# Attention of layer 1: the values and a block of ones share one product, and the halves meet by a shuffle before the division

## The chip, the cores and the metric

The program runs on one core of a Trainium2 chip. The metric is device time in microseconds (us) for one execution of the whole program, with inputs and outputs in the chip's memory.

## What is computed

Eight sequences of 256 positions and 512 features pass through two layers. Each layer is layer norm with a modulation (shift and scale from a small projection of `c`), an attention-like part, a gated residual, then the same again with a feed-forward part. Layer 0 has a state-space scan in place of attention. The diff touches the attention of layer 1 alone, cut to what matters:

```python
x = L0_attn_x                                   # (8, 256, 512)
...
h = _layernorm(x, axis=-1) * (1 + ca) + sa
x = x + ga * _L1_attn_ref(h, wq, wk, wv, wo)

def _L1_attn_ref(x, wq, wk, wv, wo):
    n_head = 32
    h = C // n_head                             # 16 features a head
    q, k, v = (proj(w) for w in (wq, wk, wv))
    q, k = _apply_rope(q, sin, cos), _apply_rope(k, sin, cos)
    scores = jnp.einsum('bnth,bnsh->bnts', q, k) * (1.0 / math.sqrt(h))
    scores = jnp.where(causal, scores, -jnp.inf)
    attn = jax.nn.softmax(scores, axis=-1)
    out = jnp.einsum('bnts,bnsh->bnth', attn, v)
    return jnp.einsum('btc,dc->btd', out.transpose(0, 2, 1, 3).reshape(B, T, C), wo)
```

## The kernel before

The program has three stages in a row: a prologue with the modulation, layer 0, and layer 1 (`layer1`), which takes roughly the last 720 us. Layer 1 loops over the 8 batches; `body(b, p, n, nn, part)` writes out the order of one iteration by hand, the same list for every engine, and each engine's `part(step, b, i)` issues what it has in a step. In an iteration the attention of batch b runs together with the feed-forward part of the batch before (p) and with the queries and keys of the next one (n). Engines meet at counting semaphores: `S(name, per)` makes a signal that rises `per` times a batch; `wait(eng, signal, b, k)` waits for its k-th rise in batch b and `before(...)` for that of the batch before. An engine takes its instructions strictly in the order written.

The attention has two passes. The first (steps `score` 0 to 15, one per pair of head groups) forms masked scores in the PSUM tensor `bank` and takes row maxima on VectorE. The second (steps `weigh` and `values`, units u = 0 to 7) forms the scores again, transposed and with the maximum subtracted (L1497, L1537, L1540), ScalarE takes exponentials of two pairs a unit into `PT` (L1385), and `values(b, u)` multiplies `PT` with the values `V` (L1559). `bank` has room for two pairs, so the mask product that opens a pair waits for the exponential of the pair two before.

`V` keeps 48 columns for two heads of a group: the 16 of the even head, 16 of zeros, the 16 of the odd head. With columns 0 to 31 as weights an even unit gets [numerator | 0] on 32 output partitions, with columns 16 to 47 an odd unit gets [0 | numerator], and both add up in the same place. The row sums are formed in the same way with `heads` = [ones | zeros | ones] as weights. Numerators stand in the PSUM tensor `pv`, row sums in `tp`, and each unit therefore has four groups of four products (for two halves `s` of the positions, numerator and sum); the four products of a group write four different strips of 32 partitions.

A step `divide` i (0 to 3) needs units 2i and 2i + 1. VectorE takes the reciprocal of the sums (L1439) and multiplies with the numerators (L1441), ScalarE casts the result to its high part `ath` (L1389), GpSimd subtracts to get the low part `atl` (in `low`, L1310). Divisions 0, 1 and 2 stand in the order after `weigh` of units 3, 5 and 7, division 3 after the last `values`. Value products 4 and 6 wait for divisions 0 and 1 (`half == 0 and k >= 2`), since they reuse the same banks. After division 3 the next batch's iteration opens with `score` 0 and 1, then `v` 0, whose projection into `pv` waits for all divisions of the batch before. The projection with `wo` (`proj`, step of p) comes later and waits for the low parts; for the last batch it comes at once, in `end`. `stack` is the DMA work that brings the next batch's queries and keys, in two halves; `score` 0 waits for the first.

## Time and profile before

| | us |
|---|---|
| median of 3 runs | 1682.19 |
| lowest and highest | 1681.79, 1689.19 |
| the profiled execution's own time | 1680.04 |
| its span, first to last instruction | 1678.3 |
| TensorE busy | 1363.6 |
| VectorE busy | 1137.9 |
| ScalarE busy | 719.4 |
| GpSimd busy | 271.7 |

The mean granted TensorE clock was 0.908 of full speed. Engines are PE (TensorE matmul), PEld (its weight loads), DVE (VectorE), ACT (ScalarE), POOL (GpSimd), SP (the queue that issues DMAs). Every row of a timeline has its start from the span's beginning, how long it took, engine, line, operation, what it writes and reads, shape and count (instructions alike that follow each other are merged), and in brackets the idle time of the engine ahead of it with what ended it.

### The profile page before, as it was taken

The numbers are of one execution on the slowest core, as the hardware profiler recorded it, in microseconds if no ns is written. First come the engines' busy times: TensorE is split into PE (matmuls) and PEld (weight loads), VectorE is DVE, ScalarE is ACT, GpSimd is POOL, SyncE is SP. The second block draws the span as 40 slices with busy tenths as digits, with TensorE's granted clock in tenths as the row PEclk, the third lists the DMA queues.
The fourth block names the chain that finished last, engine by engine and source line by source line (L and its number), as shares of the span: only waits on it lengthen the run. The fifth ranks groups of instructions, "written<-read, shape, count | busy, mean of one in ns | idle before, by whom it ended". The sixth has DMA issues, their size and how long they took to land. (4 is left out here: it accounts for less than half of the span.)

```text
span 1678.3 us, 23850 instructions
## 1 busy us (share of the span) xinstructions
PE 1363.6 (81%) x9154; PEld 1020.3 (61%) x9154; DVE 1137.9 (68%) x1036; ACT 719.4 (43%) x1483; POOL 271.7 (16%) x301
## 2 busy tenths in 40 slices
PE   5617689797979798898958178898999999999896
PEld 1215466676757576666746155767677777676665
DVE  4539999999999999999744254545454545453432
ACT  2276465656665655655331133242424242424141
POOL 0000000101010100001030021323232323232112
PEclk9758789999999999899989587999999999999797
DMA  9431111121121121211201627151616152525110
GB/s 376 152 143 51 63 70 64 46 82 50 51 83 62 63 82 63 82 51 45 100 20 57 128 82 128 58 128 45 131 51 133 51 127 56 123 48 122 26 41 19
DMA packets 61881, 140.72 MB, mean 84 GB/s; under 512 B 14400, under 2 KB 32192, under 8 KB 53632
## 3 DMA queue, kind: packets, MB, share of 16 engines
q1 hardware_dynamic: 61824, 139.94, 28.7%
q8 instruction: 38, 0.62, 0.2%
q14 instruction: 19, 0.16, 0.0%
HBM read 113.69 MB, written 25.69 MB: 83 GB/s over the span
## 5 line engine op out<-in xcount | busy, mean ns | idle before, releaser
L939 DVE TENSOR_TENSOR_SCAN l_early<-l_early 128x2048 f32<-128x2048 f32 x64 | 282.8, 4419 | 10.3 <-ACT l_early L782 9.4
L992 PE MATMUL pv<-l_early,fr_ident 128*128 128x256 f32 x1024 | 243.5, 393 | 29.7 <-DVE l_early L945 29.7
L1008 PE MATMUL gu<-l_h2h,w 128*128 128x256 f32 (+1 forms) x704 | 202.2, 321 | 66.4 <-POOL l_h2l L759 33.6
L992 PEld LDWEIGHTS pv<-l_early,fr_ident 128*128 128x128 f32 x1024 | 199.8, 197 | 75.7 <-DVE l_early L945 35.4
L782 ACT ACTIVATE l_early<-l_early,l_A 128x255 f32<-128x255 f32 x512 | 210.5, 500 | 33.4 <-DVE l_early L925 31.5
L1008 PEld LDWEIGHTS gu<-l_h2h,w 128*128 128x128 f32 (+1 forms) x704 | 145.9, 207 | 82.4 <-DVE l_hh L962 39.8
L1008 PE MATMUL gu<-l_h2l,w 128*128 128x256 f32 (+1 forms) x704 | 187.6, 300 | 0.0
L1018 PE MATMUL op<-w,l_hh 128*128 128x512 f32 (+1 forms) x352 | 170.3, 612 | 8.5 <-DVE l_hh L962 8.5
L1425 DVE TENSOR_REDUCE l_nm<-l_bank 128x6 f32<-128x768 f32 x128 | 118.2, 953 | 75.7 <-PE l_bank L1518 74.8
L911 DVE TENSOR_TENSOR l_early<-l_early,shared 128x2048 f32<-128x2048 f32 x64 | 160.0, 2500 | 0.0
L1008 PEld LDWEIGHTS gu<-l_h2l,w 128*128 128x128 f32 (+1 forms) x704 | 146.5, 208 | 4.1 <-issue 3.6
L945 DVE TENSOR_TENSOR l_early<-l_early,shared 128x2048 f32<-128x2048 f32 x64 | 146.1, 2282 | 0.0
L750 POOL TENSOR_TENSOR l_rs<-l_ve,fr_mhalf 128x2 f32<-128x2 f32 x16 | 29.9, 1869 | 654.5 <-ACT l_ve L794 654.5
L1385 ACT ACTIVATE shared<-l_bank 128x768 f32<-128x768 f32 x128 | 96.8, 808 | 75.1 <-PE l_bank L1540 75.1
L1439 DVE RECIPROCAL l_fh<-tp 128x256 f32<-128x256 f32 x32 | 56.2, 1758 | 80.5 <-PE tp L1559 80.5
L1497 PE MATMUL l_bank<-l_maskb,l_identb 128*128 128x256 bf16 x256 | 52.9, 290 | 63.4 <-ACT l_maskb L1342 33.6
L1018 PEld LDWEIGHTS op<-w,l_hh 128*128 128x128 f32 (+1 forms) x352 | 64.6, 199 | 65.2 <-issue 51.5
L286 PE MATMUL l_bank<-w 128*128 128x256 f32 x256 | 82.1, 321 | 9.5 <-DVE l_nm L1425 6.2
L1310 POOL TENSOR_TENSOR w<-l_fh,w 128x256 fp32r<-128x256 f32 x64 | 47.5, 746 | 247.2 <-ACT w L1389 148.4
L232 ACT COPY shared<-pv 128x512 f32<-128x512 f32 x32 | 18.8, 586 | 155.1 <-PE pv L288 133.2
L287 PE MATMUL l_bank<-w 128*128 128x256 f32 x256 | 79.4, 310 | 0.0
L288 PE MATMUL l_bank<-w,l_wl 128*128 128x256 f32 x256 | 78.8, 308 | 0.0
(188 smaller groups left out, 2707.3 us busy)
## 6 DMA issues: line engine op xcount, KB each, us to landing
shared<-s_bc SPq DMA_DIRECT2D x32, 1024.0 KB, 6.4
fr_late<-s_qk SPq DMA_DIRECT2D x192, 128.0 KB, 6.0
shared<-in_wmod SPq DMA_DIRECT2D x4, 2048.0 KB, 13.0
raw<-in_w SPq DMA_DIRECT2D x8, 1024.0 KB, 13.0
s_qk<-shared SPq DMA_DIRECT2D x32, 256.0 KB, 2.2
s_qk<-fr_rpl SPq DMA_DIRECT2D x32, 256.0 KB, 2.5
shared<-in_w SPq DMA_DIRECT2D x14, 512.0 KB, 4.8
shared<-s_rows SPq DMA_DIRECT2D x24, 256.0 KB, 4.0
```

The costliest lines, as they stand in the source:

```text
L286: pe.matmul(out_, a_h, b_h, start=first, stop=False)
L287: pe.matmul(out_, a_h, b_l, start=False, stop=False)
L288: return pe.matmul(out_, a_l, b_h, start=False, stop=last)
L782: ins = act.activation(dA[:, s, n, 1:T], dt[:, k, 1:T], ACT.Exp, scale=A[:, k, h * NH + n:h * NH + n + 1])
L911: dve.tensor_tensor(w[:, s], dtx[:, k].unsqueeze(1).broadcast_to([P, NH, T]), Bb[:, h], ALU.mult).then_inc(b_ready.sem, 1)
L939: dve.tensor_tensor_scan(ws, dA[:, i % DR].rearrange("p n t -> p (n t)"), ws, 0.0, ALU.mult, ALU.add).then_inc(scanned.sem, 1)
L945: dve.tensor_tensor(w[:, i % WR], w[:, i % WR], Cb[:, i // KT], ALU.mult).then_inc(w_ready.sem, 1)
L992: ins = pe.matmul(ys[:, k], ident[:], w[:, s, n], start=False, stop=(h == HALF - 1 and k % 2 == 1 and n == NH - 1), skip_group_check=True)
L1008: ins = pe.matmul(gu[0:r, s, g, :], wk, hk, start=(k == 0 and part_ is h2h), stop=last)
L1018: ins = pe.matmul(op[:, t, :], hh[0:r, s, t * P:(t + 1) * P], w0f[0:r, a:a + D], start=(m == 0), stop=(m == MI - 1))
L1385: act.activation(PT[:, g % PR], bank[:, 2 * (g % 2):2 * (g % 2) + 2, 0:3 * P], ACT.Exp).then_inc(exp_ready.sem, 1)
L1425: dve.tensor_reduce(nm[:, :, :, i].rearrange("p c r -> p r c"), bank[:, 2 * (i % 2):2 * (i % 2) + 2, 0:3 * P] .rearrange("p r (c n) -> p r ...
```

## The change

`V` has ones where it had zeros. An even unit's product with columns 0 to 31 now gives [numerator of the even head | its row sum], into `pv` alone; an odd unit's with columns 16 to 47 gives [row sum of the odd head | its numerator], into `tp` alone. The products with `heads` are gone, so a unit has two groups of four products in place of four. The division puts the halves together: with `side` (a 1 or 0 for each partition, by which half of its 32 it is in), ScalarE copies the second tensor scaled by either mask into `fh` and `sums`, VectorE adds the first tensor scaled by the other mask; then `fh` holds the row sums, with halves crossed, and `sums` the numerators. A shuffle within each 32 partitions exchanges the halves of `fh`, and reciprocal and multiply follow. The high part moves from ScalarE to GpSimd. `side` is made once, at the start of the layer, by two sums over the identity matrix on VectorE.

```diff
-        heads = sb("heads", [P, 3 * HD])
+        side = sb("side", [P, 2])
+        sums = sb("sums", [P, 2, T])
...
-        num_of, den_of = (lambda k, t=t: t[:, k % 2, (k // 2) * T:(k // 2 + 1) * T] for t in (pv, tp))
+        first_of, second_of = (lambda k, t=t: t[:, k % 2, (k // 2) * T:(k // 2 + 1) * T] for t in (pv, tp))
...
-        att_ready = S("att_ready", 2 * KT)
+        side_ready = S("side_ready", 0)
+        part_ready = S("part_ready", 2 * KT)
+        att_ready = S("att_ready", 5 * KT)
...
 GpSimd
-            pool.memset(heads[:, 0:HD], 1.0).then_inc(set_up.sem, 1)
-            pool.memset(heads[:, HD:2 * HD], 0.0).then_inc(set_up.sem, 1)
-            pool.memset(heads[:, 2 * HD:3 * HD], 1.0).then_inc(set_up.sem, 1)
-            pool.wait_ge(set_up.sem, 5)
...
-                    pool.memset(V[:, :, :, HD:2 * HD], 0.0).then_inc(set_up.sem, 1)
+                    pool.memset(V[:, :, :, HD:2 * HD], 1.0).then_inc(set_up.sem, 1)
                 elif step == "divide":
+                    wait(pool, att_ready, b, 5 * i + 5)
+                    pool.tensor_tensor(ath[:, i], fh[:, i % 2], one[:].broadcast_to([P, T]), ALU.mult
+                                       ).then_inc(ath_ready.sem, 1)
                     low(atl[:, i], fh[:, i % 2], ath[:, i], atl_ready, ath_ready, b, i + 1)
...
 ScalarE
+            act.wait_ge(side_ready.sem, 2)
             act.wait_ge(const_in.sem, 32)
...
                 elif step == "divide":
-                    wait(act, att_ready, b, 2 * i + 2)
-                    act.copy(ath[:, i], fh[:, i % 2]).then_inc(ath_ready.sem, 1)
+                    wait(act, pv_done, b, 2 * i + 2)
+                    if i >= 2:
+                        wait(act, atl_ready, b, i - 1)
+                    act.activation(fh[:, i % 2], second_of(i), ACT.Copy, scale=side[:, 0:1]).then_inc(part_ready.sem, 1)
+                    act.activation(sums[:, i % 2], second_of(i), ACT.Copy, scale=side[:, 1:2]).then_inc(part_ready.sem, 1)
...
 VectorE
-            dve.wait_ge(set_up.sem, 5)
+            for j in range(2):
+                dve.tensor_reduce(side[:, j:j + 1], ident[:].rearrange("p (q r) -> p q r", r=2 * HD)[:, :, j * HD:(j + 1) * HD],
+                                  AX.XY, ALU.add).then_inc(side_ready.sem, 1)
+            dve.wait_ge(side_ready.sem, 2)
...
                 elif step == "divide":
-                    wait(dve, pv_done, b, 2 * i + 2)
-                    if i >= 2:
-                        wait(dve, atl_ready, b, i - 1)
-                    dve.reciprocal(fh[:, i % 2], den_of(i)).then_inc(att_ready.sem, 1)
-                    wait(dve, att_ready, b, 2 * i + 1)
-                    dve.tensor_tensor(fh[:, i % 2], num_of(i), fh[:, i % 2], ALU.mult).then_inc(att_ready.sem, 1)
+                    s = i % 2
+                    wait(dve, part_ready, b, 2 * i + 1)
+                    dve.scalar_tensor_tensor(fh[:, s], first_of(i), side[:, 1:2], fh[:, s], ALU.mult, ALU.add
+                                             ).then_inc(att_ready.sem, 1)
+                    wait(dve, part_ready, b, 2 * i + 2)
+                    wait(dve, att_ready, b, 5 * i + 1)
+                    dve.scalar_tensor_tensor(sums[:, s], first_of(i), side[:, 0:1], sums[:, s], ALU.mult, ALU.add
+                                             ).then_inc(att_ready.sem, 1)
+                    dve.stream_shuffle(fh[:, s], fh[:, s], [(j + HD) % 32 for j in range(32)]
+                                       ).then_inc(att_ready.sem, 1)
+                    wait(dve, att_ready, b, 5 * i + 3)
+                    dve.reciprocal(fh[:, s], fh[:, s]).then_inc(att_ready.sem, 1)
+                    wait(dve, att_ready, b, 5 * i + 4)
+                    dve.tensor_tensor(fh[:, s], sums[:, s], fh[:, s], ALU.mult).then_inc(att_ready.sem, 1)
...
 TensorE, values(b, u)
                 if half == 0 and k >= 2:
-                    wait(pe, att_ready, b, 2 * (k - 1))
+                    wait(pe, att_ready, b, 5 * (k - 1))
...
-                    for of in (num_of, den_of):
-                        for j in range(KT):
-                            left = V[:, s, KT * k + j, vs] if of is num_of else heads[:, vs]
-                            ins = pe.matmul(of(k)[32 * j:32 * j + 32, ts], left, PT[:, (2 * u + j // 2) % PR, j % 2, cs_],
-                                            start=(half == 0 and s == 0), stop=(half == 1 and s == 1),
-                                            skip_group_check=True)
+                    for j in range(KT):
+                        ins = pe.matmul((first_of, second_of)[half](k)[32 * j:32 * j + 32, ts], V[:, s, KT * k + j, vs],
+                                        PT[:, (2 * u + j // 2) % PR, j % 2, cs_], start=(s == 0), stop=(s == 1),
+                                        skip_group_check=True)
...
 TensorE, step v
-                        before(pe, att_ready, b, 2 * KT)
+                        before(pe, att_ready, b, 5 * KT)
```

## Rows read from the trace of the kernel before

**Rows 1.** The page, busy us (share of the span) and instructions of each engine.
```profile
PE 1363.6 (81%) x9154; PEld 1020.3 (61%) x9154; DVE 1137.9 (68%) x1036; ACT 719.4 (43%) x1483; POOL 271.7 (16%) x301
```

**Rows 2.** Timeline, one unit of the second pass in the third batch.
```profile
1193.93 1.51 ACT L1385 ACTIVATE shared<-l_bank 128x768 f32<-128x768 f32 x2 [1.53 <-PE l_bank L1540]
1193.97 0.64 PE L1559 MATMUL pv<-shared 128*32 128x256 f32 x8
...
1194.42 0.61 PE L1559 MATMUL tp<-shared,l_heads 128*32 128x256 f32 x8
...
1194.86 0.40 PE L1559 MATMUL pv<-shared 128*32 128x128 f32 x8
...
1195.41 0.61 PE L1497 MATMUL l_bank<-l_identb,l_maskb 128*128 128x256 bf16 x4
...
1196.51 1.51 ACT L1385 ACTIVATE shared<-l_bank 128x768 f32<-128x768 f32 x2 [1.07 <-PE l_bank L1540]
```

**Rows 3.** Timeline, where TensorE was early (second batch), and the third batch's first value products.
```profile
1115.59 0.11 PEld L1497 LDWEIGHTS l_bank<-l_identb,l_maskb 128*128 128x128 bf16 x2 [0.26 <-ACT shared L1385]
...
1116.49 0.81 ACT L1385 ACTIVATE shared<-l_bank 128x768 f32<-128x768 f32 x1 [0.94 <-PE l_bank L1540]
...
1191.39 0.64 PE L1559 MATMUL pv<-shared 128*32 128x256 f32 x8 [0.31 <-issue]
```

**Rows 4.** Timeline, from the third batch's last exponentials to the next batch.
```profile
1205.97 1.76 DVE L1439 RECIPROCAL l_fh<-tp 128x256 f32<-128x256 f32 x1 [3.04 <-PE tp L1559]
...
1206.84 1.51 ACT L1385 ACTIVATE shared<-l_bank 128x768 f32<-128x768 f32 x2 [1.07 <-PE l_bank L1540]
...
1207.76 0.42 DVE L1441 TENSOR_TENSOR l_fh<-pv,l_fh 128x256 f32<-128x256 f32 x1
...
1208.24 0.41 ACT L1389 CAST w<-l_fh 128x256 fp32r<-128x256 f32 x1
1208.41 0.16 PEld L1559 LDWEIGHTS pv<-shared 128*32 128x32 f32 x8 [0.29 <-ACT shared L1385]
...
1210.07 1.76 DVE L1439 RECIPROCAL l_fh<-tp 128x256 f32<-128x256 f32 x1 [1.88 <-PE tp L1559]
...
1211.87 0.42 DVE L1441 TENSOR_TENSOR l_fh<-pv,l_fh 128x256 f32<-128x256 f32 x1
...
1212.35 0.50 PE L286 MATMUL pv<-w,fr_hh 128*128 128x512 f32 x1 [0.93 <-DVE l_fh L1441]
```

**Rows 5.** Windows (length, busy time by engine, PEclk, DMA share, GB/s), after that hand-over.
```profile
1209.90:1229.30 19.40, 18.47 (x108) 12.95 (x105) 9.48 (x10) 3.63 (x9) 5.98 (x9) 1.00 0.56 89
```

**Rows 6.** Groups by line and form: count, busy us, mean ns of one, idle before.
```profile
L854 ACT ACTIVATE l_early<-pv,l_colB 128x256 f32<-128x256 f32 x32 | 12.5, 474 | 74.9 <-PE pv L992 50.7 <-issue 24.3
...
L1468 DVE SCALAR_TENSOR_TENSOR l_fh<-l_bank,l_b,l_fh 128x256 f32<-128x256 f32 x32 | 15.5, 484 | 84.2 <-ACT l_fh L1401 84.2
...
L1310 POOL TENSOR_TENSOR w<-l_fh,w 128x256 fp32r<-128x256 f32 x64 | 47.5, 746 | 247.2 <-ACT w L1389 148.4 <-ACT w L1355 98.9
```

**Rows 7.** Timeline, four scaled copies of layer 0 one behind the other.
```profile
196.14 1.57 ACT L854 ACTIVATE l_early<-pv,l_colB 128x256 f32<-128x256 f32 x4 [10.15 <-PE pv L992]
```

**Rows 8.** Timeline, hand-over after the first batch, and the last batch's end.
```profile
1034.53 1.51 ACT L1385 ACTIVATE shared<-l_bank 128x768 f32<-128x768 f32 x2 [1.07 <-PE l_bank L1540]
...
1041.02 0.79 PE L286 MATMUL pv<-w,fr_hh 128*128 128x512 f32 x1
...
1624.97 1.51 ACT L1385 ACTIVATE shared<-l_bank 128x768 f32<-128x768 f32 x2 [1.07 <-PE l_bank L1540]
...
1631.62 0.80 PE L286 MATMUL pv<-w 128*128 128x512 f32 x1 [3.58 <-POOL w L1310]
```

**Rows 9.** Windows, around the start of the eighth batch.
```profile
1549.50:1552.90 3.40, 2.25 (x33) 1.30 (x24) 2.80 (x3) 0.41 (x1) 0.14 (x2) 1.00 1.02 159
1552.90:1556.30 3.40, 3.40 (x9) 2.65 (x9) 1.11 (x2) 0.00 (x0) 0.63 (x1) 0.50 1.01 162
```

**Rows 10.** Timeline, a unit's exponentials while the granted clock was 0.50.
```profile
1017.66 1.51 ACT L1385 ACTIVATE shared<-l_bank 128x768 f32<-128x768 f32 x2 [1.33 <-PE l_bank L1540]
```

6 lines of the change are left out of this document (3 added, 3 removed).

## Prediction

> **What bounds the kernel now.** I began with the busy shares on the profile's page: TensorE leads with 1363.6 us of 1678.3, VectorE has 1137.9 and ScalarE 719.4 [rows 1]. A share over the whole program does not say what a change in one stage is worth, so I went to the timeline of the stage that the diff touches, the second pass of layer 1's attention. One of its eight units in one of the eight batches, at 1193.93 us, reads like this [rows 2]. ScalarE takes two exponentials in 1.51 us (to 1195.44), then sits idle 1.07 us. Meanwhile TensorE runs the unit's value products: a group into pv, one into tp, and the two short groups, 1193.97 to 1195.41, 1.44 us; then the mask and score products of the next unit (L1497, L1537, L1540) from 1195.41 to about 1196.55, 1.14 us. The period is 2.58 us and TensorE has no real gap, so at first sight it is the bound and the diff takes away half of what it does for 1.44 us.
>
> The reader should see a second chain in the same rows. A unit's exponentials wait for its score products, and the mask products of the second head pair wait for the exponentials before (they share a PSUM slot). One place has TensorE early, so that this handshake alone sets the pace: a weight load at 1115.59 released by ScalarE, and the next exponential after 0.94 us of idle ScalarE [rows 3]. The floor of a unit is therefore 1.51 + 0.94 = 2.45 us, only 0.13 us below the present 2.58.
>
> Third, the hand-over to the next batch [rows 4]. The last exponentials end at 1206.84 + 1.51 = 1208.35 (call this E). VectorE's third division began at 1205.97, **before** E, and was over at about 1208.2. The last value products (released by ScalarE 0.06 us after E) are followed by the fourth reciprocal, which runs 1210.07 to 1211.83; the multiply ends at 1212.29, and TensorE starts the next batch's value projection at 1212.35, E + 4.0, after 0.93 us idle "<-DVE l_fh L1441". So the division is on the path here. In the stretch after it TensorE is busy 18.47 of 19.40 us [rows 5]: what is lost at the hand-over is not won back there.
>
> **The change part by part.** *Half of the value products go.* Per unit one group of 0.45 and one of about 0.2 us (1193.97 to 1194.42, and half of 1194.86 to 1195.41) [rows 2], 0.65 us, 64 times 41.6 us of TensorE time. TensorE's own order then needs 2.58 - 0.65 = 1.93 us a unit, under the floor of 2.45. So units 3 to 7 win 0.13 us each. Unit 2 wins more: its first value products start late, at 1191.39, after the output step of the batch before, and the exponentials have 1.53 us of idle before them [rows 2, 3]; with 0.65 us less in between they fall to the 0.94 floor, -0.58 us. Unit 1 has no value products ahead and stays.
>
> *ScalarE gets two scaled copies out of PSUM per division and loses one cast.* The same form (Copy, a scale per partition, PSUM, 128x256) takes 474 ns [rows 6], and four of them 1.57 us, so they start 0.37 us apart [rows 7]. They stand behind the pair of exponentials of units 3, 5 and 7, where the cast stands now (it starts at E - 0.11 [rows 4]), and end at E + 0.73, within the 0.94 us of idle: nothing lost in ScalarE.
>
> *VectorE's division* was reciprocal 1.76 and multiply 0.42 [rows 4]. It becomes two scalar_tensor_tensor at 484 ns (same form, PSUM and a scalar per partition [rows 6]), a shuffle, and the same reciprocal and multiply. No row has a shuffle: it moves 256 columns in one pass, as the multiply does at 0.42 us, which is the lower bound; the upper is the 1.76 us of the reciprocal, the longest 128x256 operation here. A gain is excluded, since it is an added operation. I take 0.45, as one source and one result are nearest to the multiply. The Trainium skill, page "VectorE: DVE Perf Modes", section "The perf-mode tier table (the rule you actually need)", has shuffles at about 2400 ns for 2048 elements, by which I would estimate 0.30 us here; by it the sum below would be 2.4 us less; no run so far shows it.
>
> Chain of one division, from the start of the first copy F: 0.47 copy, 0.03 handshake, 0.48, 0.03, 0.48, shuffle 0.45 (0.06 overlap), 0.04, 1.76, 0.04, 0.42 = F + 4.15.
>
> *The wait that moves.* This is the main term. VectorE's division needed only the value products; now it needs ScalarE's copies, which are queued behind the exponentials of the unit. So the third division can no longer run beside the last unit: it starts at F = E - 0.11 and ends at E + 4.04. The fourth stands behind it on VectorE (its copies are ready by E + 2.0) and takes 0.48 + 0.03 + 0.48 + 0.39 + 0.04 + 1.76 + 0.04 + 0.42 = 3.64, to E + 7.68. TensorE's value projection waits for that, and VectorE's maxima of the next batch are queued behind it: E + 7.73 in place of E + 4.0, **+3.7 us** per hand-over. The Trainium skill, page "TensorE: Matmul & The Clock Gate", section "Architectural detail: the array is 16× 32×32, not 1× 128×128", calls the queues of ScalarE and VectorE strictly first in, first out; by that the copies cannot slip ahead of the exponentials. The trace agrees: the cast, whose input was ready at 1208.19, starts at 1208.24, when the exponentials are through [rows 4].
>
> Seven hand-overs: the first two have TensorE later already (first projection at 1041.02 against exponentials over at 1036.04, E + 4.98 [rows 8]; the second, read the same way, lies 0.24 lower), so they lose 2.7 and 3.0; five lose 3.7: 24.2 us. The DMA that brings the scores' operands is what holds those two back; it lands before the new 7.7 and is hidden. The last batch has the output projection next, released by GpSimd at 1631.62, E + 5.14 [rows 8]. GpSimd now makes the high part too, two passes of 746 ns [rows 6] for one cast and one pass: 7.68 + 1.6 = 9.3, +4.1. In the other batches both passes end by E + 9.3, 1.6 us after the value projection may start, and the projection that needs them stands behind two of those and six score steps.
>
> *Divisions 0 and 1 inside the pass.* Ready at E3 + 4.04 of unit 3, but value products 4 (and 6) want them at E3 + 2.45 + 0.94 = 3.4. TensorE waits 0.7, of which its slack hides all but 0.15. So the pass wins 0.58 + 5 x 0.13 - 0.15 = 1.06 us a batch, **-8.5** in all.
>
> *Clock.* At a hand-over TensorE will be idle about 5 of 7 us. Before the seventh hand-over it was busy 2.25 of 3.40 us, and the granted clock was then 0.50 (1.2 GHz) for the next 3.40 us, in which nine products ran [rows 9]. Half the speed for 3.40 us costs up to 1.70; I take 1.55, since not all of a product's time is streaming (0.79 us in place of 0.50 [rows 8, 4]). The first hand-over has it too (that 0.79 us). Five new ones: **+7.8**. Bounds: none, and twice that.
>
> *Start.* Three memsets fewer on GpSimd; ScalarE's first casts now wait for two small sums on VectorE. No row has such a sum; with operands of 128x64 each should lie under the 0.48 us of the 128x256 operations [rows 6], so the bounds are 0 and 1; I take +0.4.
>
> Sum: -8.5 + 24.2 + 4.1 + 0.4 + 7.8 = +28.0. The profiled execution took 1680.04 (span 1678.3 and 1.7 around it), so 1708.0. The median of the runs is 2.15 above it: **1710**.
>
> **Rivals.** *A, the other side: TensorE's order is the bound everywhere.* Then all 41.6 us come back: 1641. It speaks for it that TensorE shows no gap in a unit; against it the floor of 2.45. It decides if exponentials and handshake took under 1.93 us. *B, the division hides.* Only the pass's 8.5 remain: 1674. It needs the two divisions to end by E + 4.0, which they do only if the third starts before E, and ScalarE's order forbids that. *C, the shuffle costs 1.76.* Two of them are on each of eight hand-overs: 16 x 1.31 = 21 more, 1731. *D, the second pass itself falls to 1.2 GHz*, since TensorE now idles a fifth of each unit. A unit at that clock had 1.33 us of idle ScalarE [rows 10] in place of 0.94: +0.39 x 56 = 22; if TensorE's doubled 1.93 ruled, +78. So 1732 to 1788. Against it: the gaps are 0.5 us, and a stretch with 5% idle keeps the full clock [rows 5].
>
> **How the numbers follow.** Forecast 0.74, A 0.04, B 0.07, C 0.08, D 0.07. About 0.5% (8.4 us) is what a measurement can tell from no change: A is faster, B counts as same, the rest slower. The range 1692 to 1738 runs from a clock that costs nothing with a part of the division hidden, up to a slow shuffle and some more of the low clock.
>
> **What would show it.** Exponentials with 0.94 us idle ahead of them in the pass; the third division ending about 4 us after the last exponential; the first value projection at E + 7.7 with some 3 us of idle released by VectorE; a shuffle near 0.45 us; a granted clock of 0.5 after each hand-over. I am wrong if the third division starts before the last exponentials, or if TensorE is already waiting for something else at E + 7.

## The result, and the profile after

The changed kernel takes 1707.88 us in the median of 4 runs (1705.99 to 1709.85), the kernel before on the same chip 1682.98: a ratio of 1.014, interval 1.0119 to 1.0161, so 25 us slower. The profiled execution took 1709.85, its span 1706.9 against 1678.3. The 28.6 us between the two spans are what has to be explained.

The page of the changed kernel: span, then busy us (share) and instructions of each engine, then the shares of the chain that ended last.
```profile
span 1706.9 us, 22100 instructions
...
PE 1337.6 (78%) x8130; PEld 990.3 (58%) x8130; DVE 1181.3 (69%) x1166; ACT 733.8 (43%) x1515; POOL 291.8 (17%) x330
...
PE 20%; DVE 8%; issue 6%; POOL 5%; ACT 3%; DMA 1%; SPq 0%; ACTq 0%; DVEq 0%; POOLq 0%
```
Against [rows 1] TensorE is busy 26.0 us less and issues 1024 products fewer (64 units of 16), yet the program is longer. The value products themselves are busy 42 us less (97.9 before, 55.5 after); the rest of TensorE's work takes 16 us more, and the mean granted clock is 0.896 where it was 0.908. VectorE has 43.4 us more, of which the two additions and the shuffle are 32 x (0.48 + 0.48 + 0.44) = 45. A reader who ranked engines by busy time would have forecast a gain.

**The pass.** Timeline of the changed kernel, units 2 and 3 of the third batch (compare [rows 2]).
```profile
1201.38 1.51 ACT L1387 ACTIVATE shared<-l_bank 128x768 f32<-128x768 f32 x2 [0.94 <-PE l_bank L1557]
...
1201.42 0.86 PE L1574 MATMUL tp<-shared 128*32 128x256 f32 x16
...
1202.95 0.39 PE L1514 MATMUL l_bank<-l_identb,l_maskb 128*128 128x256 bf16 x2 [0.31 <-ACT shared L1387]
...
1203.92 1.51 ACT L1387 ACTIVATE shared<-l_bank 128x768 f32<-128x768 f32 x2 [1.02 <-PE l_bank L1557]
```
The value products of a unit are one merged group of 0.86 us. The four groups of [rows 2] took 1.50 us, from 1193.97 to the end of the fourth:
```profile
1195.07 0.40 PE L1559 MATMUL tp<-shared,l_heads 128*32 128x128 f32 x8
```
The mask product after them, which had followed at once, now waits for ScalarE's exponential. The gap of ScalarE ahead of unit 2 fell from 1.53 to 0.94 us, that of unit 3 from 1.07 to 1.02. Unit to unit it is 2.64, 2.45, 2.54, 2.45, 2.46, 2.57, 2.45 us in this batch, 17.56, against 2.64, 3.04, 2.58, 2.67, 2.50, 2.58, 2.58, 18.59, before: the floor of 2.45 is where the gain ends. The granted clock is at full speed all through this pass:
```profile
1197.00:1215.00 18.00, 15.38 (x201) 8.96 (x199) 12.20 (x21) 12.48 (x20) 3.10 (x5) 1.00 0.71 170
```

**The hand-over.** Timeline of the changed kernel from the third batch's last exponentials to the next value projection; E is 1213.85 + 1.51 = 1215.36 (compare [rows 4]).
```profile
1213.85 1.51 ACT L1387 ACTIVATE shared<-l_bank 128x768 f32<-128x768 f32 x2 [0.94 <-PE l_bank L1557]
...
1214.41 0.86 PE L1574 MATMUL pv<-shared 128*32 128x256 f32 x16 [0.46 <-DVE l_fh L1458]
...
1215.25 0.48 ACT L1393 ACTIVATE l_fh<-tp,l_side 128x256 f32<-128x256 f32 x1
1215.42 0.86 PE L1574 MATMUL tp<-shared 128*32 128x256 f32 x16
...
1215.61 0.49 ACT L1394 ACTIVATE l_sums<-tp,l_side 128x256 f32<-128x256 f32 x1
...
1215.76 0.48 DVE L1447 SCALAR_TENSOR_TENSOR l_fh<-pv,l_side,l_fh 128x256 f32<-128x256 f32 x1 [1.41 <-ACT l_fh L1393]
...
1216.28 0.48 DVE L1451 SCALAR_TENSOR_TENSOR l_sums<-pv,l_side,l_sums 128x256 f32<-128x256 f32 x1
...
1217.16 1.75 DVE L1456 RECIPROCAL l_fh<-l_fh 128x256 f32<-128x256 f32 x1
...
1218.42 0.39 PE L1514 MATMUL l_bank<-l_maskb,l_identb 128*128 128x256 bf16 x2 [2.15 <-DMA fr_late<-s_qk]
...
1218.95 0.42 DVE L1458 TENSOR_TENSOR l_fh<-l_sums,l_fh 128x256 f32<-128x256 f32 x1
1219.29 0.48 DVE L1447 SCALAR_TENSOR_TENSOR l_fh<-pv,l_side,l_fh 128x256 f32<-128x256 f32 x1
...
1220.69 1.75 DVE L1456 RECIPROCAL l_fh<-l_fh 128x256 f32<-128x256 f32 x1
...
1222.47 0.42 DVE L1458 TENSOR_TENSOR l_fh<-l_sums,l_fh 128x256 f32<-128x256 f32 x1
...
1222.95 0.79 PE L286 MATMUL pv<-w,fr_hh 128*128 128x512 f32 x1 [2.97 <-DVE l_fh L1458]
```
Both copies of the third division start when the last exponentials are through (the first at E - 0.11, the second 0.36 us later). The two reciprocals, one of which lay before E in [rows 4], now both lie behind it: third division over at E + 4.01, fourth at E + 7.53, projection at E + 7.59. TensorE gets its operands for the score step from the DMA at 1218.42, long before, and stands idle 2.97 us more. The first product of the projection takes 0.79 us, where that of [rows 4] took 0.50.

Windows of the changed kernel around the same projection (columns as in [rows 5]).
```profile
1215.36:1219.90 4.54, 2.33 (x28) 1.24 (x28) 4.00 (x8) 1.57 (x5) 0.95 (x2) 1.00 1.09 197
1219.90:1223.00 3.10, 0.13 (x3) 0.05 (x1) 2.93 (x6) 0.00 (x0) 0.91 (x3) 0.51 0.99 174
1223.00:1226.40 3.40, 3.40 (x8) 2.72 (x9) 1.82 (x2) 0.00 (x0) 1.32 (x2) 0.50 0.22 46
```
From E to 1219.90 TensorE was busy 2.33 of 4.54 us, at the full clock. In the next 3.10 us it was busy for 0.13, and the clock was granted at 0.51; in the 3.40 us after that it did 8 products at a granted clock of 0.50 (1.2 GHz).

Groups of the changed kernel (count, busy us, mean ns of one, idle before).
```profile
L1453 DVE STREAM_SHUFFLE l_fh<-l_fh 128x256 f32<-128x256 f32 x32 | 14.1, 440 | 0.0
L1393 ACT ACTIVATE l_fh<-tp,l_side 128x256 f32<-128x256 f32 x32 | 15.3, 477 | 2.4 <-PE tp L1574 2.4
L1447 DVE SCALAR_TENSOR_TENSOR l_fh<-pv,l_side,l_fh 128x256 f32<-128x256 f32 x32 | 15.4, 482 | 53.9 <-ACT l_fh L1393 53.5
```
The added operations cost what the nearest rows of before had promised [rows 6]: 477 ns for the copy, 482 for the addition, 440 for the shuffle. VectorE stands idle 53.5 us waiting for the copies. That is no more than it had waited before, 80.5 us for TensorE ahead of its reciprocals; what costs time is where the wait now ends, behind E.

All eight batches, worked out from the timelines of the two kernels (pass: first exponential to E; last column of each pair: E to the next projection):
```
batch   pass before  pass after   E to projection before  after
1          21.21        19.85            4.98              7.73
2          20.29        19.29            4.74              7.59
3          20.10        19.07            4.00              7.59
4          20.13        19.07            3.99              7.59
5          20.13        19.07            3.99              7.79
6          20.12        19.07            4.06              7.59
7          20.03        18.75            4.22              7.73
8          20.04        18.75            5.14              9.21
sum       162.05       152.92       29.98 + 5.14      53.61 + 9.21
```
So of the 28.6 us the passes give -9.1, the seven hand-overs +23.6, the last batch +4.1, the seven stretches from a value projection to the next pass +8.1, and the rest is ahead of the first exponential (+1.4) and behind the last projection (+0.5). Of the 1.4, 1.3 were there before layer 1 began (the first statistics row is at 946.46 in place of 945.12), which the diff doesn't touch; the two sums at the start of the layer take 0.34 us together.

### The profile page after: what moved, and what is told of

The parts are those of the page before. It is cut to its first block and busy times, and to the rows that moved or that the text cites. A ratio compares the mean times of both kernels' runs of the same rounds, so it can differ in the third digit from the quotient of the medians.

```text
span 1706.9 us, 22100 instructions
## 1 busy us (share of the span) xinstructions
PE 1337.6 (78%) x8130; PEld 990.3 (58%) x8130; DVE 1181.3 (69%) x1166; ACT 733.8 (43%) x1515; POOL 291.8 (17%) x330
## 5 line engine op out<-in xcount | busy, mean ns | idle before, releaser
L1018 PE MATMUL op<-w,l_hh 128*128 128x512 f32 (+1 forms) x352 | 166.7, 601 | 8.5 <-DVE l_hh L962 8.5
L286 PE MATMUL pv<-fr_hh,fr_late 128*128 128x256 f32 x256 | 77.3, 302 | 0.8 <-DVE shared L1463 0.8
L1514 PEld LDWEIGHTS l_bank<-l_maskb,l_identb 128*128 128x128 bf16 x256 | 16.2, 100 | 98.8 <-issue 60.2
```

Source lines behind the costliest of these rows:

```text
L286: pe.matmul(out_, a_h, b_h, start=first, stop=False)
L1018: ins = pe.matmul(op[:, t, :], hh[0:r, s, t * P:(t + 1) * P], w0f[0:r, a:a + D], start=(m == 0), stop=(m == MI - 1))
```

## The experiments

Below, "E1 to E8" is the time from the first batch's last exponentials to the eighth's, from each timeline: seven whole periods, without the start and the end. It is 590.4 us before and 614.4 after. Diffs are against the changed kernel where nothing else is said.

### The halved products alone

Half the products, and the division of the kernel before: the reciprocal of one tensor times the other, with the high part cast on ScalarE again. The halves are not brought together, so the output is not the attention's.
```diff
...
 GpSimd
-                    wait(pool, att_ready, b, 5 * i + 5)
-                    pool.tensor_tensor(ath[:, i], fh[:, i % 2], one[:].broadcast_to([P, T]), ALU.mult
-                                       ).then_inc(ath_ready.sem, 1)
...
 ScalarE
...
-                    act.activation(fh[:, i % 2], second_of(i), ACT.Copy, scale=side[:, 0:1]).then_inc(part_ready.sem, 1)
-                    act.activation(sums[:, i % 2], second_of(i), ACT.Copy, scale=side[:, 1:2]).then_inc(part_ready.sem, 1)
+                    wait(act, att_ready, b, 2 * i + 2)
+                    act.copy(ath[:, i], fh[:, i % 2]).then_inc(ath_ready.sem, 1)
...
 VectorE (its two additions, shuffle, reciprocal and multiply are taken out)
+                    wait(dve, pv_done, b, 2 * i + 2)
+                    if i >= 2:
+                        wait(dve, atl_ready, b, i - 1)
+                    dve.reciprocal(fh[:, s], second_of(i)).then_inc(att_ready.sem, 1)
+                    wait(dve, att_ready, b, 2 * i + 1)
+                    dve.tensor_tensor(fh[:, s], first_of(i), fh[:, s], ALU.mult).then_inc(att_ready.sem, 1)
```


> Half of the change alone: the value products are halved as in the changed kernel, but the division is the one of before (reciprocal of the second tensor, multiply with the first, cast on ScalarE), so the halves are not brought together and the output is not the attention's. Theory (a unit of the second pass is bound by exponentials and handshake, 1.51 + 0.94 us): ScalarE idles 0.94 us or a little less ahead of each unit's exponentials, the pass is about 1.1 us shorter than before, the third division ends before the last exponentials, the next value projection starts 3.3 to 4.6 us after them; 1672 to 1679 us. Rival A (TensorE's order is the bound): 41.6 us less than before, 1641.

Measured: 1678.65 us, ratio 0.9993 (0.9961 to 1.0025). The pass is 18.89 us, 1.2 shorter than before, and the program is nowhere near the 41.6 us of TensorE's time shorter: rival A falls. But even the 9.6 us by which the seven passes between E1 and E8 are shorter don't arrive. Timeline of this kernel at its fourth hand-over, E = 1297.24:
```profile
1300.10 0.42 DVE L1445 TENSOR_TENSOR l_fh<-pv,l_fh 128x256 f32<-128x256 f32 x1
...
1300.85 0.39 PE L1501 MATMUL l_bank<-l_maskb,l_identb 128*128 128x256 bf16 x2 [2.70 <-DMA fr_late<-s_qk]
...
1302.54 0.79 PE L286 MATMUL pv<-w,fr_hh 128*128 128x512 f32 x1
```
The division is over at E + 3.28, but the score step ahead of the projection waits for the DMA of the next batch's queries and keys until E + 3.6, and the projection starts at E + 5.30. Over the seven hand-overs it lies between E + 3.82 and E + 8.62. Their sum is 36.2 us against 30.0 before, which is 6.3 of the 9.6 us back. The stretches from a projection to the next pass give back another 4.2: the granted clock at the start of the projection is 0.50 to 0.60 after six of the seven hand-overs, where it was low after two. E1 to E8 is 591.2 us, as before. With the division at its old price the next thing late is the DMA, and with it the clock.

### The shuffle left out

Without the shuffle each head's numerator is divided by the other head's row sum, so the output is not the attention's. The counts of `att_ready` fall from 5 to 4 a division.
```diff
-                    dve.stream_shuffle(fh[:, s], fh[:, s], [(j + HD) % 32 for j in range(32)]
-                                       ).then_inc(att_ready.sem, 1)
...
```


> The changed kernel without the shuffle, so each head's numerator is divided by the other head's row sum. Theory (both last divisions lie on the hand-over in full): two times 0.44 us less at each of eight hand-overs and 0.1 to 0.2 in the pass, 1708 - 7 - 1 = 1700. If only the fourth division were on the path: 1704. If other waits end last: 1708.

Measured: 1698.97, ratio 1.0107 (1.0078 to 1.0137). Timeline at the fourth hand-over, E = 1297.14:
```profile
1304.14 0.80 PE L286 MATMUL pv<-w,fr_hh 128*128 128x512 f32 x1 [3.51 <-DVE l_fh L1456]
```
The projection starts at E + 7.00, 0.59 earlier than after, and in the last batch at E + 8.49, 0.72 earlier. A division's chain from its first addition to its reciprocal, by the timelines, is 1.40 us with the shuffle (1215.76 to 1217.16) and 1.11 without it (1297.54 to 1298.65): in the chain a shuffle costs 0.30 us, as it overlaps its neighbours and the two additions stand 0.59 apart without it where they were 0.52. E1 to E8 falls by 6.1 us, of which 4.6 are the seven hand-overs and 1.2 the passes. The expected 1700 was met in part by luck: it had 0.44 us for each shuffle, the hand-overs show 0.30, and the 8.9 us between the medians hold more than these two terms. The shuffle is still one of the smaller terms.

### The copies ahead of the exponentials

ScalarE's copies of divisions 0 to 2 stand ahead of the exponentials of units 3, 5 and 7 instead of behind them; nothing is left out.
```diff
             for u in range(UN):
+                if u in (3, 5, 7):
+                    part("copies", b, (u - 3) // 2)
                 part("weigh", b, u)
...
             part("values", b, UN - 1)
+            part("copies", b, KT - 1)
             part("divide", b, KT - 1)
...
 ScalarE
-                elif step == "divide":
+                elif step == "copies":
```


> The changed kernel with ScalarE's two copies of divisions 0, 1 and 2 ahead of the exponentials of the same unit in place of behind them; all work is kept. Theory (their place behind the exponentials makes the third division late and the fourth queue behind it): the third division ends about 1.6 us after the last exponentials in place of 4.0, the value projection starts at 5.2 in place of 7.6; 8 times 2.4 us less, and up to 2 us less in the pass: 1686 to 1689, or down to 1680 if the clock stays up too. Rival (it is the added work itself that costs, wherever it is queued): 1708.

Measured: 1685.35, ratio 1.0034 (1.0011 to 1.0057) against 1.014 for the changed kernel. E1 to E8 is 18.7 us shorter by the order of two instructions. Timeline at the third hand-over, E = 1204.94:
```profile
1202.45 0.48 ACT L1396 ACTIVATE l_fh<-tp,l_side 128x256 f32<-128x256 f32 x1
...
1203.43 1.51 ACT L1390 ACTIVATE shared<-l_bank 128x768 f32<-128x768 f32 x2
...
1204.38 1.75 DVE L1459 RECIPROCAL l_fh<-l_fh 128x256 f32<-128x256 f32 x1
...
1207.91 1.75 DVE L1459 RECIPROCAL l_fh<-l_fh 128x256 f32<-128x256 f32 x1
...
1210.17 0.80 PE L286 MATMUL pv<-w,fr_hh 128*128 128x512 f32 x1 [0.95 <-DVE l_fh L1461]
```
The copies fit into ScalarE's idle time; the exponentials don't start later (the pass is even 0.4 us shorter, 18.64). The third division's reciprocal begins before E again, and the projection starts at E + 5.23 (twice later, 5.77 and 6.70, where the DMA was late). This shows the main term: the position of the copies in ScalarE's queue. It is not all of the loss. The third hand-over was at E + 3.99 before, 7.59 after, and is 5.23 here: 2.4 of the 3.6 us are the position, the other 1.2 the added operations of the division, as the rival had it. Over E1 to E8 that is 18.7 of 24.0 us, and 5.3 are left.

### TensorE released by the second addition

TensorE may overwrite `pv` and `tp` once both additions have read them. The changed kernel makes it wait for the multiply, three steps later. Nothing is left out.
```diff
-                    wait(pe, att_ready, b, 5 * (k - 1))
+                    wait(pe, att_ready, b, 5 * (k - 1) - 3)
...
-                        before(pe, att_ready, b, 5 * KT)
+                        before(pe, att_ready, b, 5 * KT - 3)
```


> The changed kernel, with TensorE waiting for the second addition of a division (the last reading of pv and tp) in place of its last multiply; no work is changed. Theory (the value projection waits for the whole fourth division only because of the counter, while VectorE's maxima are still queued behind it): the projection starts 4.9 to 5.0 us after the last exponentials in place of 7.6, the third score step then waits for the first maxima at 8.5, so that 1.6 to 1.9 us of the 2.7 are kept; with up to 2 us in the pass: 1692 to 1697. Rival (VectorE's division and maxima alone set the hand-over): 1706 to 1708.

Measured: 1687.39, ratio 1.0043 (1.002 to 1.0065), 4.6 us below the expected range. The expectation had reckoned that a third of the earlier start would be lost again in a wait for VectorE's maxima, and the stretches after the projection are no longer than in the changed kernel. Timeline at the fourth hand-over, E = 1297.84:
```profile
1302.29 0.48 DVE L1451 SCALAR_TENSOR_TENSOR l_sums<-pv,l_side,l_sums 128x256 f32<-128x256 f32 x1
...
1302.83 0.80 PE L286 MATMUL pv<-w,fr_hh 128*128 128x512 f32 x1 [0.27 <-DVE l_sums L1451]
```
E + 4.99 in place of 7.59. In three batches the score steps, which had waited for the DMA of the stack, ended later (5.67, 6.69 and 7.56). This edit and the one before mend the same wait from two sides, so their gains don't add up. With both together:

> ScalarE's copies ahead of the exponentials, and TensorE waiting only for the second addition. Theory: the additions of the fourth division are over 2.6 us after the last exponentials, so the projection waits for the score steps, and these for the DMA of queries and keys (2.6 to 4.4 after): it starts at 4.2 to 5.9 in place of 5.2 to 6.7, 2 to 5 us less than with the copies alone, 1680 to 1684. If the DMA did not hold it, 1675.

Measured: 1684.23, ratio 1.0014 (0.9992 to 1.0037). Now no hand-over waits for the division. Timeline at the fifth, E = 1377.44:
```profile
1382.13 0.61 PE L1517 MATMUL l_bank<-l_maskb,l_identb 128*128 128x256 bf16 x2 [3.77 <-DMA fr_late<-s_qk]
```
The score step waits for the DMA, and the projection behind it starts at E + 7.22. Its tensor is free at about E + 2.6, as the next version shows. The two score steps take 2.53 us, where those of the changed kernel took about 1.5 in the third batch: a pair of mask products takes 0.61 us here and 0.39 there. So the low clock lengthens the hand-over itself, too. Over the seven batches the projection starts between E + 3.28 and E + 7.98.

### The projection ahead of the score step

`both`, and the projection that needs no DMA stands first.
```diff
-            scores(0, 1)
             part("v", b, 0)
-            scores(2, 3)
+            scores(0, 1)
             part("v", b, 1)
+            scores(2, 3)
```


> As the one before, with the value projection's first half ahead of the first two score steps and its second half ahead of the next two. Theory (after both repairs TensorE waits at the hand-over for the DMA of queries and keys, which the projection does not need): the projection starts 2.7 us after the last exponentials and covers the DMA; 1 to 2 us less per batch, 1668 to 1677, faster than either kernel. Rival (VectorE's division, over at 5.2, and the maxima behind it are the bound by then): as the one before.

Measured: 1679.29, ratio 0.9981 (0.9965 to 0.9998), 2 us above the expected range. Timeline and window of this kernel at the fourth hand-over, E = 1291.93:
```profile
1294.56 0.79 PE L286 MATMUL pv<-w,fr_hh 128*128 128x512 f32 x1 [1.71 <-DVE l_sums L1454]
```
```profile
1294.50:1297.60 3.10, 3.04 (x7) 2.46 (x8) 2.54 (x4) 0.00 (x0) 0.99 (x2) 0.50 1.07 196
```
The projection now starts at E + 2.63 in every batch, but at a granted clock of 0.50: seven products in 3.10 us. TensorE stood idle 1.71 us ahead of it. What seems to be missing is the clock.

### What the clock costs

The changed kernel with 40 mask products after a batch's last value products, whose results are overwritten.
```diff
...
+                if g == 0:
+                    before(pe, exp_ready, b, HP - 1)
+                    for again in range(20 if not (isinstance(b, int) and b == 0) else 0):
+                        for r in range(2):
+                            diagonal(o(r), identb, maskb)
```


> The changed kernel with 40 small products on top (the mask product repeated, at 0.11 us each about 4.4 us) between the last value products and the first score step of each batch but the first; they are overwritten. They need no DMA, so unlike the repeated score steps they begin at once, 0.9 us after the last exponentials, end at 5.3 and leave 1.5 us for the two score steps before the value projection's 7.6. Theory (1.2 GHz after the hand-over costs about 1.3 us each time): the projection runs at a granted clock of 1.0 and the time falls by about 9 us to 1697 to 1701. Rival (the low clock costs nothing that shows): 1708.

Measured: 1694.69, ratio 1.0084 (1.0054 to 1.0113), 2 us below the expected range. Timeline and window at the third hand-over, E = 1207.74:
```profile
1208.59 4.76 PE L1514 MATMUL l_bank<-l_maskb,l_identb 128*128 128x256 bf16 x42
...
1215.35 0.50 PE L286 MATMUL pv<-w,fr_hh 128*128 128x512 f32 x1 [0.82 <-DVE l_fh L1458]
```
```profile
1215.40:1218.80 3.40, 3.40 (x18) 2.46 (x18) 1.81 (x2) 0.28 (x2) 1.33 (x2) 1.00 0.99 147
```
The 42 are the 40 and the score step's own two. The projection still starts at E + 7.61, the division is untouched; but in the 3.40 us after it TensorE does 18 products at the full 2.4 GHz where the changed kernel did 8 at half of it. E1 to E8 falls by 12.6 us, 1.8 a hand-over on average. The stretches from a projection to the next pass, from the timelines of three kernels, show that the hand-overs differ:
```
after batch    1      2      3      4      5      6      7     sum
before       61.86  60.34  60.74  60.95  61.07  60.87  53.79  419.6
after        63.35  62.24  62.12  62.09  62.03  61.67  54.27  427.8
kept_warm    60.41  61.03  61.34  60.29  61.10  59.78  51.33  415.3
```
Before, only the first and the seventh hand-over were followed by the low clock; after, all seven. Behind the five newly cold ones the stretches are 6.2 us longer, 1.2 each, and `kept_warm` takes 6.6 back. The first and the seventh were cold already and are 2.0 us longer all the same. The granted clock stays low longer there, as the 9 us after the first batch's projection show, before and after:
```profile
1041.00:1050.00 9.00, 9.00 (x40) 6.63 (x39) 3.00 (x4) 0.65 (x2) 0.13 (x1) 0.82 0.84 106
1043.80:1052.80 9.00, 8.98 (x33) 6.42 (x34) 3.52 (x4) 0.65 (x2) 1.34 (x2) 0.70 0.56 74
```
Behind the seventh the same 9 us have 0.81 before and 0.76 after. `kept_warm` takes 5.9 us back behind these two. With the clock kept up the seven stretches are 4.3 us shorter than in the kernel before, so the clock is enough to explain the +8.1 between the two kernels; how it divides over the seven is not one price times five.

The score steps issued three times ahead of the first projection (to see whether TensorE has time to spare there):
```diff
-                for r in range(2):
-                    diagonal(o(r), identb, maskb)
+                for again in range(3 if g < 2 and not (isinstance(b, int) and b == 0) else 1):
+                    for r in range(2):
+                        diagonal(o(r), identb, maskb)
... (the score products after them stand in the same loop)
```


> The changed kernel with the first two score steps of every batch but the first issued three times over, which fills TensorE's idle time at the hand-over by about 3 us and leaves the result alone. Theory (the low granted clock after a hand-over costs 1.2 to 1.5 us each): the clock stays at 1.0 through the value projection and the time falls by 7 to 9 us, to 1700. Rival (the low clock costs nothing that shows): 1708, or more by what the repeated products delay.

Measured: 1721.53, ratio 1.0223 (1.018 to 1.0265): the expectation missed by 20 us. Timeline and windows at the third hand-over, E = 1219.16:
```profile
1222.80 0.39 PE L1514 MATMUL l_bank<-l_maskb,l_identb 128*128 128x256 bf16 x2 [2.73 <-DMA fr_late<-s_qk]
...
1229.88 0.79 PE L286 MATMUL pv<-w,fr_hh 128*128 128x512 f32 x1
```
```profile
1222.80:1223.50 0.70, 0.70 (x6) 0.41 (x6) 0.70 (x2) 0.00 (x0) 0.25 (x1) 1.00 0.72 129
1223.00:1230.00 7.00, 7.00 (x37) 3.59 (x35) 4.56 (x9) 0.00 (x0) 2.69 (x4) 0.54 0.83 141
```
These products had to wait for the DMA, 2.73 us, and started at E + 3.64. The clock was still full then, and the first pair of mask products took 0.39 us; within the next 0.8 us it fell, though TensorE was busy by then, and the six steps took 7.1 us in all. The projection came at E + 10.72. The 40 mask products of `kept_warm` need no DMA and began at E + 0.85. That they begin early is the likely reason why they keep the clock; the two runs also differ in the products they add, so it is argued here and not shown. The traced execution took 1729.62, the longest of four from 1710.87 on, so its E1 to E8 overstates the median's loss.

### The products twice

The changed kernel with every value product issued twice, so that TensorE has as much to do as before.
```diff
-                    for j in range(KT):
+                    for j in 2 * tuple(range(KT)):
```


> The changed kernel with every value product issued twice, so that TensorE has as many as before the change (the second half of the positions then adds up twice, and the output is not the attention's). Theory: the pass is as long as before the change (1.0 to 1.3 us more a batch), the copies of the fourth division are still ready ahead of VectorE, so the hand-over stays at 7.6 us: 8 to 10 us more, 1716 to 1718. Rival A (TensorE's order is the bound): 41.6 us more, 1750.

Measured: 1722.35, ratio 1.0253 (1.023 to 1.0275): 14.5 us over the changed kernel, where 8 to 10 were expected. Timeline of the third batch, unit 2's exponentials and the projection at the hand-over, E = 1217.22:
```profile
1202.33 1.51 ACT L1387 ACTIVATE shared<-l_bank 128x768 f32<-128x768 f32 x2 [1.53 <-PE l_bank L1557]
...
1224.81 0.79 PE L286 MATMUL pv<-w,fr_hh 128*128 128x512 f32 x1 [4.08 <-DVE l_fh L1458]
```
The gap of 1.53 us of [rows 2] is back, and the pass is 20.57 us, 1.5 over the changed kernel's 19.07 and 0.47 over the kernel before's: the value products now also stand behind the late divisions 0 and 1. The projection stays at E + 7.59, so TensorE's work has no part in the hand-over. Eight passes give 8 x 1.5 = 12 of the 14.5, and by the traces the stretches between are 3.0 us longer; what in them is longer stays open.

### A version that beats both

`v_first` with 16 mask products ahead of the projection. Nothing is left out.
```diff
 against v_first
                     if i == 0:
+                        before(pe, exp_ready, b, HP - 1)
+                        for again in range(8 if not (isinstance(b, int) and b == 0) else 0):
+                            for r in range(2):
+                                diagonal(bank[:, r, :], identb, maskb)
                         before(pe, att_ready, b, 5 * KT - 3)
```


> The version with the value projection first and both repairs, with 16 mask products on top (0.11 us each, 1.8 us) between the last value products and the projection. Theory: TensorE has no idle time left at the hand-over, the projection runs at a granted clock of 1.0 in 2.9 us in place of 4.3, and about 1.4 us less per batch are kept: 1668 to 1672, faster than the kernel before. Rival (VectorE's maxima, which begin at 5.2 us at the earliest, take the place): 1676 to 1679.

Measured: 1666.32 us (1663.55 to 1667.15), ratio 0.9917 (0.9899 to 0.9935), faster than the kernel before by 15 us and 2 us below the expected range. Timeline and window at the fourth hand-over, E = 1283.52:
```profile
1284.36 1.92 PE L1517 MATMUL l_bank<-l_maskb,l_identb 128*128 128x256 bf16 x16
...
1286.14 0.50 PE L286 MATMUL pv<-w,fr_hh 128*128 128x512 f32 x1
```
```profile
1286.10:1289.50 3.40, 3.40 (x18) 2.43 (x18) 2.53 (x3) 0.19 (x1) 1.19 (x3) 1.00 1.03 166
```
Projection at E + 2.62, at the full clock. E1 to E8 is 576.1 us.

Is this the diff's gain, or only that of the order and of the mask products? Both were put into the kernel before.
```diff
 against the kernel before
-            scores(0, 1)
             part("v", b, 0)
-            scores(2, 3)
+            scores(0, 1)
             part("v", b, 1)
+            scores(2, 3)
...
+                        before(pe, exp_ready, b, HP - 1)
+                        for again in range(8 if not (isinstance(b, int) and b == 0) else 0):
+                            for r in range(2):
+                                diagonal(bank[:, r, :], identb, maskb)
                         before(pe, att_ready, b, 2 * KT)
```


> The kernel before, with the same two moves as v_first_warm that don't belong to the diff: the value projection stands ahead of the score step, and 16 mask products, whose results are overwritten, stand ahead of it. The output is computed in full. Theory (the diff's halved products are worth something once the hand-over is mended): the old division holds the value projection at E + 3.9 here against E + 2.6 in v_first_warm (1.3 us, seven times 9), and the pass is 1.0 to 1.2 us a batch longer (8 to 9), so 1676 to 1684. Rival (all of the gain of v_first_warm is in the order and the filler, and the diff gives nothing): 1664 to 1669.

Measured: 1685.76, ratio 1.0035 (1.0018 to 1.0052), just outside what was expected and on the slow side. Timeline at the third hand-over, E = 1208.89:
```profile
1212.88 0.50 PE L286 MATMUL pv<-w,fr_hh 128*128 128x512 f32 x1 [0.57 <-DVE l_fh L1441]
```
The old division holds the projection at E + 3.99, and with the score step behind it TensorE has nothing of use to do until then. E1 to E8 is 595.9 us, 19.8 more than `v_first_warm`. The seven passes are 10.8 us longer in sum (1.46 in the third batch, 20.12 less 18.66), the seven hand-overs 9.1 (1.37 in the third, 3.99 less 2.62), the stretches between 0.1 shorter: together 19.8. So the gain needs the diff, and the diff needs the other edits.

With the mask products alone in the kernel before, order unchanged:

> The kernel before with 16 mask products after the last value products and nothing else; the output is computed in full. Two of its seven hand-overs were followed by a granted clock of 0.50, each worth some 1.5 us by the rows of after; so the theory that the clock matters only where TensorE idles gives 1677 to 1681 against 1682. Rival (the products get in the way, as TensorE has only 0.9 us to spare at the five other hand-overs): 16 x 0.12 = 1.9 us there, 1 us too many each, 1685 to 1688.

Measured: 1680.34, ratio 0.9981 (0.9966 to 0.9996), in the expected range, but not for the expected reason alone. The projection starts at E + 4.74 in five hand-overs where it was between E + 3.99 and E + 4.22, so the 16 products do get in the way, by 0.5 to 0.75 us, as the rival had it; the hand-overs are 3.5 us longer in sum and the stretches after them 2.7 shorter. E1 to E8 is 591.2 us against 590.4.

All of it in one table, from the medians and the timelines (pass of the third batch; E to projection: smallest and largest of the seven hand-overs):
```
kernel               median    ratio    pass   E to projection  E1 to E8
before              1680-1683  1        20.10    3.99-4.98       590.4
after               1707.88    1.014    19.07    7.59-7.79       614.4
old_division        1678.65    0.9993   18.89    3.82-8.62       591.2
no_shuffle          1698.97    1.0107   18.96    7.00-7.01       608.3
copies_first        1685.35    1.0034   18.64    5.23-6.70       595.7
early_release       1687.39    1.0043   18.97    4.98-7.56       597.4
both                1684.23    1.0014   18.65    3.28-7.98       594.4
v_first             1679.29    0.9981   18.65    2.62-2.75       588.2
kept_warm           1694.69    1.0084   19.08    7.59-7.73       601.9
scores_thrice       1721.53    1.0223   19.07    9.05-14.41      636.0
products_twice      1722.35    1.0253   20.57    7.58-7.72       628.1
v_first_warm        1666.32    0.9917   18.66    2.62-2.74       576.1
before_v_first_warm 1685.76    1.0035   20.12    3.90-3.99       595.9
before_warm         1680.34    0.9981   20.12    4.73-5.05       591.2
```

## Why the forecast of 1710 came near 1707.9

The mechanism was the forecast one in the pass and at the hand-over. The sum is closer than its terms deserve: the clock's term was off in two places that cancel.

**The pass, -8.5: measured -9.1.** The handshake of 0.94 us is the floor, as the row of ScalarE's gap shows in unit 2. Divisions 0 and 1 do hold up the value products 4 and 6 (0.46 us idle at 1214.41), and 0.2 us of that shows in batches 3 to 6, up to 0.4 in the others; 0.15 was taken. The measured gain is larger by 0.6 us because batches 1, 7 and 8 run with gaps of 0.86 us instead of 0.94; the last section comes back to it. The forecast's own terms, 0.58 + 5 x 0.13 - 0.15, add up to 1.08 us a batch and 8.6 in all, not 1.06 and 8.5.

**The hand-overs, +24.2: measured +23.6.** In the third batch the third division ends at E + 4.01 (forecast 4.04), the fourth at E + 7.53 (7.68), and the projection starts at E + 7.59 (7.73). Of the five hand-overs for which 3.7 was taken, three lose 3.6 to 3.8; the sixth and seventh were at E + 4.06 and 4.22 before, behind their score steps and not behind the division, and lose 3.5. `copies_first` shows the cause by moving the two instructions, `early_release` that the wait is for the multiply. The Trainium skill, page "TensorE: Matmul & The Clock Gate", section "Architectural detail: the array is 16× 32×32, not 1× 128×128", has the queues of ScalarE and VectorE strictly in order. The trace agrees: unit 5's value products, the last that the first copy needs, were through at 1212.30, GpSimd's low part of division 0 at 1211.24, ScalarE then stood idle for 0.94 us ahead of the exponentials of 1213.85, and the copy started only at 1215.25, behind them. The row that the prediction gives for this doesn't show it: the cast of [rows 4] started 0.06 us after its input was ready, and would have done so in any queue.

**The DMA "is hidden": true but for one batch**, the fifth, where the first score step waited until E + 5.26 and the projection came at 7.79. It is hidden only as long as the division is this slow: in `old_division` and `both`, in two batches of `copies_first` and in three of `early_release` the projection follows score steps that had waited for it. That was the weak point of rival B, which had the passes' 8.5 us left over once the division hides: `old_division` has a division that ends by E + 3.3, and is at 0.9993, not at 0.995.

**The last batch, +4.1: measured +4.1** (9.21 us, 9.3 forecast). GpSimd's two passes take 0.61 and 0.72 us there; 746 ns each was taken.

**The clock, +7.8: measured +8.1.** This agreement is luck. Five newly cold hand-overs were forecast at 1.55 us each; they cost 1.2 each, 6.2 in all. The first and the seventh, cold in both kernels, were put at nothing, and their low clock lasts longer after the change: another 2.0.

**The start, +0.4:** the two sums take 0.34 us together, and the time to the first exponential grows by no more than 0.1 us beyond what was late already; the difference at the start of 1.3 us that the traces show lies ahead of layer 1 and is no effect of the diff.

**The shuffle, 0.45: measured 0.44.** The estimate of 0.30 us, scaled from the figure in the Trainium skill, page "VectorE: DVE Perf Modes", section "The perf-mode tier table (the rule you actually need)", is below the measured duration, and the measurement decides. In the chain the forecast had 0.39 us for the shuffle after its overlap, and `no_shuffle` shows 0.30, since the two additions also stand closer together with it.

**The rivals.** A (1641) falls by `old_division`, and by `products_twice`, where all the products came back for 14.5 us and not 41.6. C falls by the shuffle's 440 ns. D falls by the gaps of the pass, 0.94 to 1.02 us and not 1.33, and by the granted clock of 1.00 in it. B is discussed above.

## What to carry to other kernels

Before an engine's work is halved, look for the second chain of the same rows, here the handshake between exponentials and mask products, and take the difference of the two as the gain. When an operation moves to another engine, ask what stands ahead of it in that engine's queue; 18.7 of the 24.0 us lost between E1 and E8 came back when two copies were moved ahead of a pair of exponentials of 1.51 us. And when a wait is shortened, ask at once what is late next (here a DMA, then the clock): only with the release, the order, the copies and the clock all mended did the halved products bring 0.8%.

## What the chip showed that I had not expected

Products that are thrown away can pay for themselves: in `v_first`, 16 of them, 1.92 us of TensorE in time that was nearly all idle (1.71 us), brought the granted clock of the projection from 0.50 to 1.00 and the program from 1679.3 to 1666.3 us, two medians taken on two chips on which the kernel before was at 1682.0 and 1681.2. Where TensorE had less than 1 us to spare, in `before_warm`, the same 16 products brought next to nothing.

The landing of the same DMA varies widely: the first score step was released by it between E + 1.4 and E + 6.8, from batch to batch and kernel to kernel. What it depends on was not tried.

ScalarE's gap ahead of a pair of exponentials has two values in the changed kernel, 0.94 us in batches 2 to 6 and 0.86 in batches 1, 7 and 8. These are the two ways in which the program is written: `loop` runs batches 2 to 6 in `eng.Fori`, and writes 1, 7 and 8 out. The kernel before has the same split in its second unit's gap, 1.53 against 1.45 us in batches 7 and 8. Whether the loop is the cause, and what in it takes the 0.08 us a unit, was not tried. In `copies_first` the units whose copies stand ahead of the exponentials start 2.38 us after the unit before them in every batch from the second on, inside the loop too, the others 2.45 in batches 2 to 6.
